# A fused decoder layer on one core: x scaling of the feed-forward moved to GpSimd, last pair handled by batch

### What does this kernel compute?

```python
def _act_quant(x):
    scale = 127.0 / jnp.clip(jnp.max(jnp.abs(x), axis=-1, keepdims=True), 1e-05)
    xq = jnp.clip(jnp.round(x * scale), -128.0, 127.0) / scale
    ...
def _bitlinear(x, w):
    return jnp.einsum('bsi,oi->bso', _act_quant(x), _weight_quant(w))
...
x = _layernorm(x + _bitlinear(_silu(_bitlinear(x, w_gate)) * _bitlinear(x, w_up), w_down), axis=-1)
```

### What was edited?

From pair 2 on both batches of x are scaled on GpSimd (multiply and add), at the head of its loop: the scaling of pair n+2 stands behind the output normalisation of pair n-1. The output normalisation on GpSimd becomes multiply and add, with two small operations ahead of it that form -mean/deviation. VectorE and ScalarE no longer scale x in the steady loop. For the last pair the maximum, the hidden scale, the down projection, the residual, the statistics, the normalisation and the store go batch by batch.

```diff
--- before.py
+++ after.py
@@ -109,7 +109,7 @@
         sm = sb("sm", [128, 2, 5, 2])
         od = sb("od", [128, 2, 2])
         st3, mv3 = sb("st3", [128, 2, 2, 6]), sb("mv3", [128, 2, 2, 2])
-        ve3, rs3 = sb("ve3", [128, 2, 2]), sb("rs3", [128, 2, 2])
+        ve3, rs3, nb3 = (sb(s, [128, 2, 2]) for s in ("ve3", "rs3", "nb3"))
 
 
         PA = ctx.enter_context(nc.psum_tensor("PA", [128, 2048], f32))
@@ -197,11 +197,14 @@
             sp.dma_start(xp[:, :, :], xprm).then_inc(ld_xp, 16)
             sp.dma_start(mk8[:, :], mask).then_inc(ld_mask, 16)
 
-            for n in range(PAIRS):
+            for n in range(PAIRS - 1):
                 sp.wait_ge(y_ready, 2 * n + 2)
                 sp.dma_start(out[:, 2 * n:2 * n + 2, :], yo[:, n % 2, :, :]).then_inc(out_dma[n % 2], 16)
+            for bb in range(2):
+                sp.wait_ge(y_ready, B - 1 + bb)
+                sp.dma_start(out[:, B - 2 + bb, :], yo[:, 1, bb, :]).then_inc(out_dma[1], 16)
             for i in range(2):
-                sp.wait_ge(out_dma[i], 16 * (PAIRS // 2))
+                sp.wait_ge(out_dma[i], 16 * (PAIRS // 2 + i))
 
 
         @block.gpsimd
@@ -282,31 +285,49 @@
             norm2_terms(PAIRS - 1)
             def down_scale(n):
 
-                pool.wait_ge(hmax_ready, n + 1)
                 pool.wait_ge(scales_ready, 1 if n < EARLY else 2)
                 if n >= 2:
                     pool.wait_ge(s3_ready, n - 1)
                 for bb in range(2):
                     b = 2 * n + bb
+                    pool.wait_ge(hmax_ready, n + 1 + bb * (n // (PAIRS - 1)))
                     ins = g.tensor_scalar(od[:, n % 2, bb:bb + 1], sm[:, n % 2, 0, bb:bb + 1], cod[:, b:b + 1],
                                           odmin[:, :], ALU.mult, ALU.max)
                     signal(ins, od_ready, 2 * n + bb + 1)
 
+            def x_scale(n):
+                pool.wait_ge(scales_ready, 1 if n < EARLY else 2)
+                pool.wait_ge(xt_done, n - 1)
+                for bb in range(2):
+                    b = 2 * n + bb
+                    ins = g.tensor_scalar(xm[:, n % 2, 128 * bb:128 * bb + 128], X2[:, b, :], sx[:, b:b + 1], MAGIC,
+                                          ALU.mult, ALU.add)
+                    signal(ins, (xm0_ready, xm1_ready)[bb], n + 1)
+
             down_scale(0)
             for n in range(PAIRS):
+                if n + 2 < PAIRS:
+                    x_scale(n + 2)
                 if n + 1 < PAIRS:
                     down_scale(n + 1)
+                if n + 1 == PAIRS:
+                    break
                 pool.wait_ge(var3, n + 1)
                 did(g.tensor_scalar(ve3[:, n % 2, :], mv3[:, n % 2, :, 1], LN_EPS, None, ALU.add))
                 signal(g.tensor_tensor(rs3[:, n % 2, :], ve3[:, n % 2, :], neghalf[:, 0:2], ALU.pow), rstd3, n + 1)
-                if n + 1 == PAIRS:
-                    break
+                did(g.tensor_scalar(nb3[:, n % 2, :], mv3[:, n % 2, :, 0], -1.0, None, ALU.mult))
+                did(g.tensor_tensor(nb3[:, n % 2, :], nb3[:, n % 2, :], rs3[:, n % 2, :], ALU.mult))
                 if n >= 2:
                     pool.wait_ge(out_dma[n % 2], 16 * (n // 2))
                 for bb in range(2):
-                    ins = g.tensor_scalar(yo[:, n % 2, bb, :], s3[:, n % 2, bb, :], mv3[:, n % 2, bb, 0:1],
-                                          rs3[:, n % 2, bb:bb + 1], ALU.subtract, ALU.mult)
+                    ins = g.tensor_scalar(yo[:, n % 2, bb, :], s3[:, n % 2, bb, :], rs3[:, n % 2, bb:bb + 1],
+                                          nb3[:, n % 2, bb:bb + 1], ALU.mult, ALU.add)
                     signal(ins, y_ready, 2 * n + bb + 1)
+            for bb in range(2):
+                pool.wait_ge(var3, PAIRS + bb)
+                s = slice(bb, bb + 1)
+                did(g.tensor_scalar(ve3[:, 1, s], mv3[:, 1, s, 1], LN_EPS, None, ALU.add))
+                signal(g.tensor_tensor(rs3[:, 1, s], ve3[:, 1, s], neghalf[:, 0:1], ALU.pow), rstd3, PAIRS + bb)
 
 
         @block.scalar
@@ -455,7 +476,7 @@
             ot_evac(PAIRS - 1)
 
             def h_scale(m):
-                act.wait_ge(sc_ready, m // 2 + 1)
+                act.wait_ge(sc_ready, m // 2 + 1 + m // (B - 1))
                 if m >= 2:
                     act.wait_ge(ht_done, m - 1)
                 n, bb = m // 2, m % 2
@@ -476,8 +497,6 @@
                 if n >= 1:
                     hq_evac(2 * n - 2)
                     hq_evac(2 * n - 1)
-                if n + 2 < PAIRS:
-                    x_scale(n + 2)
                 if n + 1 < PAIRS:
                     silu(2 * n + 2)
                     silu(2 * n + 3)
@@ -745,6 +764,29 @@
                 v.scalar_tensor_tensor(out=s[:, 3, :], in0=s[:, 2, :], scalar=127.0, in1=hcap[:, 2 * n:2 * n + 2],
                                        op0=ALU.mult, op1=ALU.min).then_inc(sc_ready, 1)
 
+            def h_scales_last(bb):
+
+                n = PAIRS - 1
+                s = sm[:, 1, :, bb:bb + 1]
+                dve.wait_ge(h_ready, 2 * n + 1 + bb)
+                v.tensor_reduce(s[:, 0, :], hp[:, 1, bb, :], AX.X, ALU.max,
+                                apply_absolute_value=True).then_inc(hmax_ready, 1)
+                dve.wait_ge(hmax_ready, n + 1 + bb)
+                need(mark(v.reciprocal(s[:, 2, :], s[:, 0, :])))
+                v.scalar_tensor_tensor(out=s[:, 3, :], in0=s[:, 2, :], scalar=127.0, in1=hcap[:, 2 * n + bb:2 * n + bb + 1],
+                                       op0=ALU.mult, op1=ALU.min).then_inc(sc_ready, 1)
+
+            def down_last(bb):
+                n = PAIRS - 1
+                dve.wait_ge(dn_done, n + 1 + bb)
+                dve.wait_ge(od_ready, 2 * n + 1 + bb)
+                dve.wait_ge(y_ready, 2 * n - 2)
+                v.scalar_tensor_tensor(out=s3[:, 1, bb, :], in0=PB[3 - bb][:, 0:128],
+                                       scalar=od[:, 1, bb:bb + 1], in1=X2[:, 2 * n + bb, :],
+                                       op0=ALU.mult, op1=ALU.add).then_inc(s3_ready, 1)
+                dve.wait_ge(s3_ready, n + 1 + bb)
+                stats(s3[:, 1], st3[:, 1], mv3[:, 1], range(bb, bb + 1), var3)
+
             def down(n):
                 dve.wait_ge(dn_done, n + 1)
                 dve.wait_ge(od_ready, 2 * n + 2)
@@ -758,14 +800,11 @@
                 dve.wait_ge(s3_ready, n + 1)
                 stats(s3[:, n % 2], st3[:, n % 2], mv3[:, n % 2], range(2), var3)
 
-            def norm3(n):
-                dve.wait_ge(rstd3, n + 1)
-                if n >= 2:
-                    dve.wait_ge(out_dma[n % 2], 16 * (n // 2))
-                for bb in range(2):
-                    ins = v.tensor_scalar(yo[:, n % 2, bb, :], s3[:, n % 2, bb, :], mv3[:, n % 2, bb, 0:1],
-                                          rs3[:, n % 2, bb:bb + 1], ALU.subtract, ALU.mult)
-                ins.then_inc(y_ready, 2)
+            def norm3_last(bb):
+                dve.wait_ge(rstd3, PAIRS + bb)
+                dve.wait_ge(out_dma[1], 16 * (PAIRS // 2 - 1))
+                v.tensor_scalar(yo[:, 1, bb, :], s3[:, 1, bb, :], mv3[:, 1, bb, 0:1],
+                                rs3[:, 1, bb:bb + 1], ALU.subtract, ALU.mult).then_inc(y_ready, 1)
 
 
             h_scales(0)
@@ -773,17 +812,22 @@
             x2_max(PAIRS - 2)
             norm2(PAIRS - 1)
             for n in range(1, PAIRS):
-                if n + 1 < PAIRS:
-                    x_scale(n + 1)
                 gated(2 * n)
+                if n + 1 == PAIRS:
+                    h_scales_last(0)
                 gated(2 * n + 1)
-                h_scales(n)
+                if n + 1 == PAIRS:
+                    h_scales_last(1)
+                else:
+                    h_scales(n)
                 down(n - 1)
                 if n == 1:
                     x2_max(PAIRS - 1)
                     scales(EARLY, PAIRS)
-            down(PAIRS - 1)
-            norm3(PAIRS - 1)
+            down_last(0)
+            down_last(1)
+            norm3_last(0)
+            norm3_last(1)
 
 
         @block.tensor
@@ -1035,7 +1079,16 @@
                     x_turn(n + 2)
                 h_turn(2 * n)
                 h_turn(2 * n + 1)
-            down(PAIRS - 1)
+            for bb in range(2):
+                pe.wait_ge(hq_ready, B - 1 + bb)
+                if bb == 0:
+                    pe.wait_ge(s3_ready, PAIRS - 1)
+                else:
+                    pe.wait_ge(xq_ready, PAIRS)
+                for c in range(4):
+                    ins = mm(PB[3 - bb][:, 0:128], hq[:, 1, bb, c, :], Wt[:, 2, 128 * c:128 * c + 128],
+                             start=c == 0, stop=c == 3)
+                ins.then_inc(dn_done, 1)
 
 
 def kernel(x, ctx_1024, mask_BxS_bf1, L0_attn_log_A, L0_attn_B_param, L0_attn_C_param, L0_attn_D_param,
```

### What does the profiler show before the change?

How to read it: one execution, slowest core, us unless ns; L and a number is a source line. 1 busy time by engine, 2 the same in 40 slices (tenths; PEclk the granted TensorE clock), 3 DMA queues, 4 the chain that set the end, 5 groups by cost and what they waited for, 6 DMA issues and landing times.

```text
span 154.5 us, 4839 instructions
## 1 busy us (share of the span) xinstructions
PE 107.0 (69%) x1898; PEld 81.5 (53%) x1898; DVE 126.2 (82%) x376; ACT 100.2 (65%) x174; POOL 79.3 (51%) x116
## 2 busy tenths in 40 slices
PE   0043894997479899999999993965557595557430
PEld 0042672897258767776877772743226273444320
DVE  6999999835979965979798898799799469999831
ACT  3794379920066678787776864952793868999620
POOL 8688996077536342325253340312426184777761
PEclk9999999559999999999999999997895569999955
DMA  3792189800000000000000000000000000111101
GB/s 77 243 328 93 21 313 363 341 9 4 0 4 0 4 4 0 6 0 6 4 0 4 4 0 0 4 0 4 0 2 29 7 13 21 34 38 34 34 33 34
DMA packets 3583, 8.18 MB, mean 53 GB/s; under 512 B 645, under 2 KB 1798, under 8 KB 3434
## 3 DMA queue, kind: packets, MB, share of 16 engines
q1 hardware_dynamic: 3386, 7.07, 13.3%
q10 hardware_dynamic: 176, 0.82, 1.5%
HBM read 6.75 MB, written 1.13 MB: 51 GB/s over the span
## 4 chain that ended last, share of the span: by engine, by line
PE 45%; DVE 25%; ACT 15%; issue 9%; POOL 3%; DVEq 0%; POOLq 0%; ACTq 0%
PE PB L794 19%; PE PA L794 15%; PE PB L1012 5%; DVE st L506 4%; ACT Tz L386 4%; DVE U L645 3%; ACT U L347 2%; DVE Tz L627 2%; PE PB L946 2%; ACT X L322 2%; DVE U L754 2%; PE PB L927 2%; DVE U L690 2%; ACT KM L337 2%; DVE mv L509 1%
## 5 line engine op out<-in xcount | busy, mean ns | idle before, releaser
L386 ACT ACTIVATE Tz<-PA 128x2048 f32<-128x2048 f32 x16 | 30.0, 1877 | 12.5 <-PE PA L794 12.5
L627 DVE TENSOR_SCALAR Tz<-Tz 128x1024 f32<-128x1024 f32 x32 | 21.5, 698 | 2.9 <-ACT Tz L386 2.9
L794 PE MATMUL PA<-QT,KM 32*128 32x128 f32 x512 | 18.8, 282 | 1.9 <-ACT Tz L386 1.6
L794 PEld LDWEIGHTS PA<-QT,KM 32*128 32x128 f32 x512 | 15.9, 186 | 6.0 <-issue 5.2
L273 POOL TENSOR_SCALAR ve<-mv 128x2 f32<-128x2 f32 x8 | 3.7, 461 | 28.9 <-DVE mv L509 28.9
L794 PE MATMUL PB<-Tz,vx 128*32 128x128 f32 x512 | 17.5, 276 | 0.1
L794 PEld LDWEIGHTS PB<-Tz,vx 128*32 128x32 f32 x512 | 12.9, 109 | 3.1 <-issue 1.5
L946 PE MATMUL PB<-Ws,U 128*128 128x128 f32 x16 | 3.9, 332 | 13.6 <-DVE U L681 13.6
L794 PE MATMUL PB<-x1T,Ws 128*128 128x256 f32 (+1 forms) x24 | 11.0, 543 | 2.8 <-ACT Vc L340 2.3
L794 PE MATMUL PB<-X,P 65*8 65x16 f32 x256 | 3.4, 223 | 13.1 <-ACT X L322 10.0
L1012 PE MATMUL PB<-Ws,U 128*128 128x128 f32 x64 | 10.6, 314 | 2.5 <-ACT U L462 2.5
(11 more groups left out here) (104 smaller groups left out, 274.2 us busy)
## 6 DMA issues: line engine op xcount, KB each, us to landing
Tz<-kpad SPq DMA_DIRECT2D x1, 2048.0 KB, 9.8
x<-xrev SPq DMA_DIRECT2D x4, 256.0 KB, 4.6
x1T<-ctxT SPq DMA_DIRECT2D x2, 512.0 KB, 7.9
xp<-xprm SPq DMA_DIRECT2D x1, 1024.0 KB, 11.9
out<-U SPq DMA_DIRECT2D x8, 128.0 KB, 1.9
Wf<-wfn ACTq DMA_DIRECT2D x1, 768.0 KB, 4.6
Ws<-heads_w SPq DMA_DIRECT2D x1, 384.0 KB, 7.1
rowsB<-rows SPq DMA_DIRECT2D x1, 192.0 KB, 6.5
```

What stands on the lines that cost most here:

```text
L386: a.activation(Eb[:, h:h + 2, :].rearrange("p u k -> p (u k)"), PA[:, :], ACT.Exp, scale=float(DH) ** -0.5).then_inc(exped, 1)
L627: v.tensor_scalar(Eb[:, u % 4, :], Eb[:, u % 4, :], E50, EM50, ALU.min, ALU.max).then_inc(clipped, 1)
L794: return t.matmul(o, l, r, start=start, stop=stop)
```

### How long did it take before?

| | |
|---|---|
| time, median of 2 runs | 157.46 us (157.03 to 157.89) |
| profiled execution: time, span | 156.26 us, 154.5 us |
| busy share of the span | VectorE 82%, TensorE 69%, ScalarE 65%, GpSimd 51% |
| feed-forward from about 111 us on; one steady pair (product with up at 133.45 and 137.83) | 4.37 us |
| last down residual starts; last output normalised (starts 151.48, takes 0.60) | 148.84; 152.08 us |

### What was predicted before the run?

It took VectorE and a loop through the transpose of x to bound the 4.37 us pair. Likeliest 20 us for the loop through GpSimd plus 4 us for the clock led to 181 us, 8 times in 10 between 173 and 190.

### Faster or slower?

The kernel now needs 17.4% more time.

The changed kernel took 184.22 us (median of 11 runs, 182.02 to 187.02) beside 157.62 us (155.16 to 158.38) for the kernel before in the same comparison: ratio 1.174, 95% interval [1.165, 1.183]. Ratios and intervals here compare only executions in the faster of two states, the medians take in all of them, so a ratio need not be the quotient of two medians. The profiled execution has a span of 180.2 us, 25.7 us longer than that of before. VectorE fell from 82% to 70% of the span, ScalarE from 65% to 56%, TensorE from 69% to 64%, GpSimd from 51% to 46%: every engine waits for a larger share of the time.

The account below looks back on a forecast made before the run.

Parts of the forecast that it names:

- The loop: Steady feed-forward: the loop now runs through GpSimd, delaying TensorE's transpose of x; 17 to 27 us in sum, likeliest 20.
- its own terms, 1.0, 0.65 and 3.44: GpSimd's chain before the transpose: power ending near 139.0 against 137.97, two tiny operations 0.65 us, four 128x128 operations at most.
- The price of the operations: On GpSimd: 0.43 to 0.86 us per 128x128 operation, 1.7 to 3.4 us for four, about 0.65 us for two tiny ones.
- The clock: TensorE idles more; if its clock drops towards 0.50, 4 to 8 us come on top, 4 counted.
- The end by batch: Last pair: saves at most 1.5 us, most taken back by two serial GpSimd powers and the lengthened normalisation ahead.
- The savings on VectorE and ScalarE: Steady feed-forward: the change takes 0.17 us a pair from VectorE and 0.3 us from ScalarE.

### Why was the prediction right?

The cause is the place of the scaling in GpSimd's program. GpSimd scales x of pair k+3 only behind the output normalisation of pair k, TensorE transposes that x ahead of the hidden tiles of pair k+1, and these lead to the down projection and to the statistics that GpSimd waits for next. One pair therefore passes through VectorE, GpSimd and TensorE one after another: 10.19 us a turn instead of 4.38 us. With the scaling put back on VectorE and ScalarE, and all else of the change kept, the kernel took 157.48 us, 0.991 [0.986, 0.996] of the time before. With it on GpSimd but issued ahead of the wait for the statistics, one pair early, the kernel took 157.62 to 161.48 us, and with it moved up by 1.7 us of GpSimd work, 176.22 us in a single run. Of the 25.7 us by which the profiled span grew, 18.6 us are this way through GpSimd and 8.2 us the lower clock of TensorE behind it.

- **The loop.** The prediction read it from the order of two engines' programs and from the row in which the transpose started when GpSimd had just begun the variance. It forecast the transpose 3.4 to 5.2 us later in each of pairs 4 to 7 (its own terms, 1.0, 0.65 and 3.44, give 5.1 at the top), 2 to 4 in pair 3 and 1 to 2 in pair 2. Measured from the residual to the next transpose: 3.7 us in each of pairs 4 to 7 and 2.4 us in pair 3; from GpSimd's last variance operation ahead of the feed-forward to the transpose, 1.3 us in pair 2. Together 18.6 us, for 17 to 27 forecast and 20 as likeliest. The step was right.
- **The price of the operations.** The bounds were 0.43 to 0.86 us for one 128x128 operation, 1.7 to 3.4 us for the four. Two normalisations as multiply and add took 1.00 us and two scalings 0.83 us, together 1.83 us and near the low bound (the scalings just below it, 0.415 us each), where two normalisations as subtract and multiply had taken 1.71 us; the two small operations took 0.62 us for 0.65 forecast. The 128x128 scaling took 0.367 us on GpSimd and 0.26 us on VectorE. The Trainium skill, GPSIMD Engine Reference, section Engine selection, prefers VectorE for elementwise work but calls one-input operations on GpSimd "roughly line-rate"; the trace agrees with the preference, and GpSimd took 1.4 times as long on this one-input operation. These prices set the length of the way through GpSimd; that the other engines wait it out is due to the place in the program, for at the same prices and one pair early the kernel took 157.62 to 161.48 us.
- **The clock.** This is the term that was mis-sized. The prediction gave 4 to 8 us, without showing the sum, and counted 4, as if a drop were a chance. The stretch from TensorE's transpose of x to the residual on VectorE grew by 8.2 us in all, just above that range: in the steady turns the work from the transpose up to the down projection ran at 0.50 (1.2 GHz) and took 3.87 us instead of 2.06 us at 1.00 (2.4 GHz). TensorE was idle for 5.4 us ahead of it in each of pairs 3 to 7, and it ran at the lower level every time. With 20 transposes that nothing reads put into that wait, the kernel took 177.99 us, and in two of five turns, near the full clock, the stretch was 2.69 us again: so the idle wait has a part in the drop. Why the clock fell in the other three turns stays open. The Trainium skill, TensorE: Matmul & The Clock Gate, section Part 1: The HAM clock gate, says "the default state is throttled, and activity releases the throttle". In the steady turns the rows agree: 0.50 through the 3.87 us behind the wait, 0.72 over the down projection that follows. At the start of the span they do not: the granted clock reads 1.00 over the first 8 us of the changed kernel, in which TensorE ran nothing.
- **The end by batch.** The prediction gave it at most 1.5 us and most of that back, because two powers follow one another on GpSimd. From the residual of pair 5 to the end of the span it was 13.71 us after 13.79 us before. With the scaling put back, all that is left of the change took 157.48 us, 0.991 of the time before: a gain of about 1%, which the same stretch of that trace, 13.75 us, does not show. That the two powers are what takes the gain back was not tested alone.
- **The savings on VectorE and ScalarE** (forecast as 0.17 and 0.3 us a pair) hardly show: in a steady turn VectorE was busy for 4.17 to 4.18 us after 4.21, and ScalarE for 4.18 to 4.23 us after 4.13 to 4.14; over the whole span both kernels have 126.2 and 100.2 us. They would not shorten the turn either, as VectorE waits 5.8 us in it.

The forecast of 181 us thus has a likeliest sum 1.4 us too large on GpSimd (20 for 18.6) and 4.2 us too small on the clock (4 for 8.2). The two errors have opposite signs, and that they offset in part is luck; the stretch ahead of the feed-forward, 1.1 us shorter in the profiled execution, takes some of the rest.

### What carries over to other kernels?

Before work is moved to a less busy engine, ask what stands ahead of it in that engine's program, and follow the consumer of the work back to that thing: if the consumer's result releases it, the engines run one after another, however idle each of them is. Place such work ahead of the wait, not behind it, and count over how many turns the loop then stretches: issued one pair ahead, the traced execution took 5.3 us a pair here, not the 4.6 us of the engine's own work, and about 0.8 us of that was TensorE's lower clock. A wait put ahead of TensorE can also cost clock: with 5.4 us of it in each turn the work behind ran at the lower level every time, while with 1.7 us in the steady pairs of the kernel before it ran at 1.00. Where the wait grows like this, add the work at the lower level to the sum as the likeliest case.

### What did the runs show of the hardware?

On GpSimd the same 128x128 f32 tile cost 811 ns as subtract and multiply with two operands per partition and 448 ns as multiply and add with two, 367 ns with one of them a constant; that last operation took 260 ns on VectorE. These are rows of the groups of instructions (line, engine, operation, shapes, count | busy us, mean ns | idle before), first two of the kernel before:

```profile
L307 POOL TENSOR_SCALAR U<-U,mv,rs 128x128 f32<-128x128 f32 x14 | 11.3, 811 | 1.4
...
L681 DVE TENSOR_SCALAR U<-X,sx 128x128 f32<-128x128 f32 x5 | 1.3, 260 | 0.0
```

And two of the changed kernel:

```profile
L323 POOL TENSOR_SCALAR U<-U,rs,nb 128x128 f32<-128x128 f32 x14 | 6.3, 448 | 1.5
...
L303 POOL TENSOR_SCALAR U<-X,sx 128x128 f32<-128x128 f32 x12 | 4.4, 367 | 1.2
```

Twenty transposes that nothing reads, put into TensorE's wait in each turn, did not hold the clock in every turn: with the same instructions, one turn ran at 0.95, the next at 0.84, the third at 0.97. What decides between them stays open.
